# Low halves of the shared weights made by TensorE beside the scan of link 0, and the last scatters awaited by SyncE

### What does this kernel compute?

```python
def _ssm_forward(hidden_states, z, ...):          # hidden_states: ctx, z: layernorm(x)
    x = einsum('ed,bld->bel', in_proj_w, hidden_states)
    u = silu(causal_conv4(x) + conv_b)
    x_dbl = einsum('ke,bel->bkl', x_proj_w, u)    # dt_lo (16), Bm (16), Cm (16)
    delta = softplus(einsum('er,brl->bel', dt_proj_w, dt_lo) + dt_proj_b)
    # per token t and each of 16 states:
    state = state * exp(d_t * A) + (d_t * u_t) * B_t
    y_t   = sum_over_states(state * C_t)
    return swapaxes((y + D * u) * silu(z), 1, 2)

def _moe_forward(x, ...):                         # H 512, 8 experts, top 2
    shared = (silu(x @ sh_gate_w.T) * (x @ sh_up_w.T)) @ sh_down_w.T    # inner size 1408
    out = sum over the two chosen experts e of combine[e] * expert_e(x) # inner size 352
    return out + sigmoid(x @ shared_gate_w.T) * shared

x = x + tanh(g_xattn) * ssm(ctx, layernorm(x))
x = x + tanh(g_ffn) * moe(layernorm(x))
```

### What was edited?

- The low halves of chunks 1 to 10 are made in link 0 by TensorE in 30 blocks of 512 columns, one a unit: the raw block times the fp32 identity, plus the high half times -1/64 of the identity, in one of the two banks of `ps_gu`; ScalarE writes 64 times the sum as fp16. Chunk 0 stays on VectorE.
- These banks held every second pair of decays in link 0. Link 0 now uses the scan of the later links: one pair of banks, each decay in its own instruction, and two scans of 512 columns a unit.
- The high halves, the loads of the raw weights and the stores of the halves move to other units; SyncE reads chunks 0 and 1 back after the B and C rows of link 1. GpSimd waits for fewer readouts in link 0.
- The waits for the last two scatters move from the end of GpSimd's program to the end of SyncE's.
- Some small tiles of the token lists share memory.

```diff
 def extra_in(bb, u):
     if bb == 0:
-        return u % 3 == 0 or u in GATE_UNITS_0
+        return u in GATE_UNITS_0
...
+        LOWS = 3 * (CH - 1)
+        def low_block(c, j):
+            i = c % 2
+            raw = w32[:, i, 512 * j:512 * (j + 1)]
+            if j < 2:
+                return raw, wup[:, i, 512 * j:512 * (j + 1)], wup[:, i, UPW + 512 * j:UPW + 512 * (j + 1)]
+            return raw, wdown[:, i, 0:DNW], wdown[:, i, DNW:2 * DNW]
-        da_bank0 = [ps_01[:], ps_gu[:]]
...
         @block.sync
+            def next_raw(c):
+                after(sp, s["low_ps"], 3 * (c - 2))
+                load_raw(c)
             def store_split(c):
-                sp.wait_ge(s["prep_lo"], c + 1)
+                if c == 0:
+                    sp.wait_ge(s["prep_lo"], 1)
+                else:
+                    sp.wait_ge(s["low_out"], 3 * c)
...
             for u in range(SL):
-                if u % 3 == 0 and 0 < u:
+                if u % 3 == 2 and 2 < u:
                     c = u // 3
+                    if c + 2 < CH:
+                        next_raw(c + 2)
                     store_split(c)
-                    if c + 2 < CH:
-                        load_raw(c + 2)
+            load_xn(1)
+            store_split(CH - 1)
+            store_bc(1)
+            load_bc(1, 0)
+            load_bc(1, 1)
             sp.wait_ge(stored[0], 32 * S_OF[0])
             sp.wait_ge(stored[1], 32 * S_OF[1])
             load_up(0)
             load_up(1)
-            load_xn(1)
-            store_bc(1)
-            load_bc(1, 0)
-            load_bc(1, 1)
...
             sp.wait_ge(s["base_out"], 16 * ET * B)
+            for i in range(2):
+                sp.wait_ge(y_out[i], 16 * ((NT + 1 - i) // 2))

         @block.tensor
                     if bb == 1:
-                        pe.wait_ge(s["scan_done"], SL)
+                        pe.wait_ge(s["low_out"], 3 * (CH - 1))
...
+            def weight_low(n):
+                c, j = 1 + n // 3, n % 3
+                raw, high, low = low_block(c, j)
+                if n == 0:
+                    pe.wait_ge(s["dtv_ok"], ET)
+                    pe.wait_ge(s["const_dve2"], 5)
+                if j == 0:
+                    pe.wait_ge(s["prep_hi"], c + 1)
+                after(pe, s["low_out"], n - 1)
+                pe.matmul(ps_y[n % 2][:], ident[:], raw, start=True, stop=False, skip_group_check=True)
+                pe.matmul(ps_y[n % 2][:], minus16[:], high, start=False, stop=True, skip_group_check=True)\
+                    .then_inc(s["low_ps"], 1)
             for u in range(SL):
+                if 1 <= u <= LOWS:
+                    weight_low(u - 1)
                 y_add(0, u, prod)

         @block.scalar
+            def weight_low_out(n):
+                c, j = 1 + n // 3, n % 3
+                raw, high, low = low_block(c, j)
+                act.wait_ge(s["low_ps"], n + 1)
+                act.activation(low, ps_y[n % 2][:], ACT.Copy, scale=WS).then_inc(s["low_out"], 1)
...
             for u in range(SL):
-                decay_psum(u)
-                if u % 3 == 2 and u // 3 + 1 < CH:
+                decays(0, u)
+                if u >= 3:
+                    weight_low_out(u - 3)
+                if u % 3 == 1 and u // 3 + 1 < CH:
                     split_early(u // 3 + 1)
...
+            weight_low_out(LOWS - 1)

         @block.vector
+            ve.tensor_scalar(minus16[:], ident16[:], -1.0 / WS, None, ALU.mult).then_inc(s["const_dve2"], 1)
...
             for u in range(SL):
-                scan_pair(u)
-                if u % 3 == 0 and u > 0:
-                    split_low(u // 3)
+                scan(0, u, 0)
+                scan(0, u, 1)

         @block.gpsimd
             for i in range(NT - BEHIND, NT):
                 add_rows(i)
-            for i in range(2):
-                pool.wait_ge(y_out[i], 16 * ((NT + 1 - i) // 2))
```

More of the change, by code:

```diff
@@ L181, in program @@
         ident16 = sb("ident16", [P, P], F16)
+        minus16 = sb("minus16", [P, P], F16)
         tri = sb("tri", [P, P], F16)
@@ L228, in program @@
         count = sb("count", [P, E])
-        over = sb("over", [P, E, 2])
+        over, padf = place[:, :, 0:2], place[:, :, 2:4]
         inside = sb("inside", [P, E, 2])
-        padf = sb("padf", [P, E, 2])
         pad_tile = sb("pad_tile", [P, E, 2])
         pad_row = sb("pad_row", [P, E, 2])
-        free_token = sb("free_token", [P, NT])
         listed_w = sb("listed_w", [P, NT])
@@ L238, in program @@
         tid = sb("tid", [P, NT], I32)
+        free_token = tidf
         token = sb("token", [P, TT], I32)
@@ L274, in program @@
         ps = [ps_01[:, 0, :], ps_01[:, 1, :]]
-        names = """consts conv_in win_in const_dve const_act const_dve2 da_zero
+        names = """consts conv_in win_in const_dve const_act const_dve2 ids_ok
             ctx_in xn_in xt_in bn_stats bn_aggr ln1 rstd_ok shift_ok z_ok tz_ok gate_ok inproj xp_ok conv tanh_u u_ok
             xproj_ok xdbl_ok bc_stored dt_ok dtv_ok e1_ok ln_ok x_ok corr_ok delta_ok y_init
-            front_ok da_ready dbu_first dbu_ready scan_done da_n scan_n prod_ready y_pe
+            front_ok dbu_first dbu_ready da_n scan_n prod_ready y_pe
             yg x1_ok mean_ok xc_ok sq_ok var_ok ln2 rs_ok xnorm xh_ok xl_ok logits lg_ok top_ok topi_ok
@@ L282, in program @@
             g_ready u_ready g_used u_used hi_done hlo_done down_done fin_ok base_out
-            prep_hi prep_lo experts_hi experts_lo hot_ok prefix_ok assigned list_ps listed_ok row_ids rank_ok tile_ok hots_ok pads_ok split_w
+            prep_hi low_ps low_out prep_lo experts_hi experts_lo hot_ok prefix_ok assigned list_ps listed_ok row_ids rank_ok tile_ok hots_ok pads_ok split_w
             eg_ready eu_ready egs_done eh_done ehi_done elo_done ht_ps ht_ok edown_done y_ok""".split()
@@ L437, in _ @@
             store_split(0)
-            load_raw(2)
+            next_raw(2)
             store_bc(0)
@@ L932, in softplus_rows @@
                 row_rstd(bb)
[L935 to L942, removed]
             def decays(bb, u):
@@ L949, in decays @@
                 if u == 0:
-                    act.wait_ge(s["lg_ok"], bb)
+                    after(act, s["lg_ok"], bb)
+                    act.wait_ge(s["ids_ok"], 1)
                 for n in range(2):
-                    after(act, s["scan_n"], 2 * (SL * (bb - 1) + u - 1) + n + 1)
+                    after(act, s["scan_n"], 2 * (SL * bb + u - 1) + n + 1)
                     act.activation(ps[n], delta[:, e, :], ACT.Exp, scale=amat[:, e, 2 * t + n:2 * t + n + 1])\
@@ L1243, in injected @@
                     ve.wait_ge(s["dbu_ready"], INJECTS * bb + u)
[L1245 to L1253, removed]
             def scan(bb, u, n):
                 e = u % ET
-                ve.wait_ge(s["da_n"], 2 * (SL * (bb - 1) + u) + n + 1)
+                ve.wait_ge(s["da_n"], 2 * (SL * bb + u) + n + 1)
                 if n == 0:
@@ L1265, in readout @@
                 t, e = u // ET, u % ET
[L1266 to L1269, removed]
+                ve.wait_ge(s["scan_n"], 2 * (SL * bb + u + 1))
                 after(ve, s["y_pe"], SL * bb + u - 1)
@@ L1476, in pad_places @@
                 ve.wait_ge(done, 5)
-                ve.scalar_tensor_tensor(out=over[:], in0=each(full[:]), scalar=-float(P), in1=rank[:, :, 0:2],
+                ve.scalar_tensor_tensor(out=over, in0=each(full[:]), scalar=-float(P), in1=rank[:, :, 0:2],
                                         op0=ALU.mult, op1=ALU.add).then_inc(done, 1)
                 ve.wait_ge(done, 6)
-                ve.scalar_tensor_tensor(out=inside[:], in0=over[:], scalar=0.0,
+                ve.scalar_tensor_tensor(out=inside[:], in0=over, scalar=0.0,
                                         in1=count16[:].rearrange("p (e t) -> p e t", e=E)[:, :, 0:2],
                                         op0=ALU.is_ge, op1=ALU.mult)
-                ve.scalar_tensor_tensor(out=padf[:], in0=over[:], scalar=0.0,
+                ve.scalar_tensor_tensor(out=padf, in0=over, scalar=0.0,
                                         in1=tokenf[:, 0:2].rearrange("p (o t) -> p o t", o=1).broadcast_to([P, E, 2]),
@@ L1486, in pad_places @@
                 ve.wait_ge(done, 7)
-                ve.tensor_tensor(padf[:], each(count[:]), padf[:], ALU.subtract).then_inc(done, 1)
+                ve.tensor_tensor(padf, each(count[:]), padf, ALU.subtract).then_inc(done, 1)
                 ve.wait_ge(done, 8)
-                ve.scalar_tensor_tensor(out=over[:], in0=each(tend[:]), scalar=float(P), in1=padf[:], op0=ALU.mult,
+                ve.scalar_tensor_tensor(out=over, in0=each(tend[:]), scalar=float(P), in1=padf, op0=ALU.mult,
                                         op1=ALU.is_le).then_inc(done, 1)
                 ve.wait_ge(done, 9)
-                ve.tensor_tensor(inside[:], inside[:], over[:], ALU.max).then_inc(done, 1)
```

(9 more changed lines are left out.)

### What did one profiled run look like?

The page is one execution under the profiler, slowest core; times in us unless marked ns, Lnnn a source line. Parts: engine busy times, 40 slices in busy tenths (PEclk is TensorE's granted clock), DMA queues, the critical chain, the costliest instruction groups (busy, mean ns, idle before and its releaser), DMA issues.

```text
span 1146.0 us, 13469 instructions
## 1 busy us (share of the span) xinstructions
PE 1006.7 (88%) x4344; PEld 490.1 (43%) x4345; DVE 817.5 (71%) x1048; ACT 581.6 (51%) x829; POOL 540.4 (47%) x273
## 2 busy tenths in 40 slices
PE   7566567799999999999999999888899899999994
PEld 4122122444444444444444443344344466666662
DVE  6899999789998679999877899933787322222221
ACT  3654343778674737777464876543236222222221
POOL 0376670268892137789025788612001244444432
PEclk8588889589999889999979999998999899999998
DMA  5455532343422335332234433344945577777873
GB/s 191 143 183 187 198 119 101 114 129 126 122 86 80 112 111 184 112 106 95 65 104 149 150 115 111 106 161 149 385 139 163 134 135 133 134 135 136 137 128 37
DMA packets 88224, 154.79 MB, mean 135 GB/s; under 512 B 47521, under 2 KB 48033, under 8 KB 87153
## 3 DMA queue, kind: packets, MB, share of 16 engines
q1 hardware_dynamic: 76848, 120.38, 33.5%
q0 software_dynamic: 11328, 33.82, 13.6%
HBM read 116.43 MB, written 27.53 MB: 126 GB/s over the span
## 4 chain that ended last, share of the span: by engine, by line
PE 63%; DVE 19%; issue 7%; ACT 6%; DMA 3%; POOL 0%; DVEq 0%; SPq 0%; ACTq 0%; POOLq 0%
PE ps_gu L655 13%; PE acc L782 12%; PE acc L596 12%; PE acc L677 8%; PE ps_gu L807 6%; DVE land L1261 5%; DVE land L1250 4%; PE ps L617 2%; DVE land L1271 2%; DVE w L1271 2%; PE ps_gu L565 2%; DVE land L1175 2%; PE ps_gu L581 2%; ACT L995 1%; PE ps L604 1%
## 5 line engine op out<-in xcount | busy, mean ns | idle before, releaser
L1692 POOL TENSOR_TENSOR land<-land 128x1024 f32<-128x1024 f32 x124 | 372.0, 3006 | 213.0 <-DVE land L1235 98.9
L655 PE MATMUL ps_gu<-xh,wup 128*128 128x512 f16 x704 | 219.8, 382 | 17.1 <-ACT mbuf L995 11.5
L1261 DVE TENSOR_TENSOR_SCAN land<-ps,land 128x512 f32<-128x512 f32 x192 | 223.5, 1204 | 0.4
L596 PE MATMUL acc<-w,ident 128*128 128x512 f32 x384 | 186.4, 609 | 8.6 <-DVE w L1271 8.6
L953 ACT ACTIVATE ps<-land,amat 128x512 f32<-128x512 f32 x192 | 129.7, 687 | 109.1 <-DVE land L1261 108.7
L782 PE MATMUL acc<-land,wup 128*128 x936 | 154.7, 316 | 3.9 <-issue 3.9
L655 PE MATMUL ps_gu<-xl,wup 128*128 128x512 f16 x352 | 134.5, 382 | 0.0
L1271 DVE TENSOR_TENSOR w<-land 128x1024 f32<-128x1024 f32 x96 | 129.5, 1349 | 5.9 <-PE acc L596 4.5
L596 PE MATMUL acc<-land,ident 128*128 128x512 f32 x128 | 78.8, 754 | 61.5 <-DVE land L1271 61.4
L655 PEld LDWEIGHTS ps_gu<-xh,wup 128*128 128x128 f16 x704 | 69.2, 98 | 122.6 <-issue 48.8
L1753 POOL DMA_INDIRECT out_rows<-wdown,listed x39 | 62.0, 1590 | 120.5 <-ACT wdown L1030 116.6
(11 more groups left out here) (206 smaller groups left out, 1446.9 us busy)
## 6 DMA issues: line engine op xcount, KB each, us to landing
land<-bc_dram SPq DMA_DIRECT2D x32, 1024.0 KB, 5.9
wup<-up_split SPq DMA_DIRECT2D x44, 512.0 KB, 3.4
w<-w_raw SPq DMA_DIRECT2D x11, 768.0 KB, 5.3
wdown<-down_split SPq DMA_DIRECT2D x32, 256.0 KB, 2.7
land<-x_up POOLq DMA_DIRECT2D x10, 704.0 KB, 8.3
up_split<-wup SPq DMA_DIRECT2D x11, 512.0 KB, 2.7
land<-x_nat SPq DMA_DIRECT2D x4, 1024.0 KB, 4.8
land<-x_t SPq DMA_DIRECT2D x4, 1024.0 KB, 7.3
```

What stands on the lines that cost most here:

```text
L596: last = pe.matmul(acc[:, e, :], ident[:], slots[:, e % 2, n, :], start=False, stop=(n == 1 and u >= SL - ET), skip_group_check=True)
L655: last = pe.matmul(bank[:], wup[:, slot, at:at + P], rhs[:, k, :], start=(n == 0), stop=(n == UPS // 2 - 1), skip_group_check=True)
L1261: ve.tensor_tensor_scan(st[:, e % 2, n, :], ps[n], dbu[:, e % 2, n, :], 0.0, ALU.mult, ALU.add).then_inc(s["scan_n"], 1)
L1692: pool.tensor_tensor(dbu[:, e % 2, :, :], du[:, e:e + 1, :].broadcast_to([P, 2, L]), bc[:, t % 2, 0:2, :], ALU.mult).then_inc(s["dbu_ready ...
```

### What were the times without the change?

| what | before |
|---|---|
| median of 3 runs | 1148.1 us (1145.58 to 1150.6) |
| profiled execution: own time, span | 1147.85 us, 1146.0 us |
| granted TensorE clock over the span | 0.924 |
| busy share of the span: PE, DVE, ACT, POOL | 88%, 71%, 51%, 47% |
| 130 to 170 us (scan of link 0), of 40 us: PE, DVE, ACT, POOL busy | 25.13, 39.76, 17.50, 30.91 us |
| granted clock, 130 to 170 us | 0.83 |
| granted clock, 240 to 280 us (scan of link 1) | 1.00 |

### What happened to the run time?

The kernel now needs 1.0% less time.

| what | before | after |
|---|---|---|
| median | 1145.46 us (10 runs) | 1133.18 us (10 runs) |
| ratio after to before, 95% interval | | 0.9897 [0.9876, 0.9918] |
| profiled execution: own time, span | 1147.85, 1146.0 us | 1132.3, 1130.5 us |
| granted TensorE clock over the span | 0.924 | 0.940 |
| first scan of link 0 starts | 47.01 us | 45.21 us |

The kernel is about 1.0% faster. The two profiled executions differ by 15.5 us: 10.4 us in the scan of link 0, 3.5 us in the tail and 1.8 us ahead of the first scan; the stretches between are alike. The 1.8 us are not the change's: between 20 and 34 us, ahead of the scan, TensorE had a granted clock of 0.78 in the execution after and of 0.62 in that before. Another execution of the changed kernel had 0.63 there and its first scan at 47.27 us.

A forecast was written before the change was run, and what follows sets the result against it. The prediction took the scan of link 0 to be bound by VectorE: 1148.1 - 14 (net off VectorE's path) + 2 (hold-ups by TensorE or ScalarE) - 0.5 (last wait moved) = 1135.5 us, range 1130 to 1144.

The forecast's parts named there:

- the work taken off VectorE: Scan of link 0: ten pairs of low halves leave VectorE, 19.2 us of records, about 18 us of its path.
- The form of the scan: Scan of link 0: two single scans replace each double one, adding 0.13 us a unit, 4.1 us over 32 units.
- What holds VectorE up: Scan of link 0: 2 us allowed for units where nearly full TensorE, or ScalarE with one pair of decay banks, delays VectorE.
- The tail: End of kernel: the last wait's move comes behind the last scatter's issue, worth 0 to 1 us, counted as 0.5.
- The way to slower: Scan of link 0: TensorE stays at 756 ns a record, 32 units end 38 us later, about 1186 us; slower: chance 0.05.

### Why the time fell within the range, and which terms missed

The forecast was 1135.5 us, from 1148.1 us, and the kernel took 1133.18 us. The main cause is the work taken off VectorE. In the scan of link 0 VectorE ran with practically no gap, and ten pairs of low halves of the shared weights lay on its path. With the low halves back on VectorE, and GpSimd kept off them as before, the scan of link 0 took 133.2 us; with them on TensorE and ScalarE it took 119.8 us, and 114.4 us once a transfer that stood in the way was moved. Less the 2.0 us that VectorE waited in the first of these, that is 131.2 - 114.4 = 16.8 us. By the starts of VectorE's instructions in the kernel before a pair took 1.71 us, ten of them 17.1 us. The prediction had worked out 18 us from the durations, less 0.06 us a record for their overlap: this step was right, and its size 1 us too large.

- **The form of the scan: mis-sized.** The prediction gave back 4.1 us, 0.13 us a unit, for two single scans of 1204 ns in place of a double one of 2279 ns. It had taken the overlap of records off the low halves, but not off these pairs. The records of two scans overlap too: two in a row lasted 2.33 us, and from unit to unit it was 3.51 us in either form. The stage with single scans and the low halves on VectorE was 1.0 us longer than before (131.2 against 130.2 us). The timeline of the kernel before and the later links' pairs could have told this (229.50 - 225.99 = 3.51 us there too): the distance between starts counts, not the sum of durations.
- **What holds VectorE up: another cause than named.** The prediction allowed 2 us for TensorE, nearly full, or ScalarE with one pair of banks. The allowance was too small and looked the wrong way: the loss was 5.4 us, and it went with one transfer. In two of the 32 units SyncE issued 1.8 MB of loads ahead of the stores of the halves; the later store took 9.23 and 9.13 us to land, ScalarE waited for it for 3.7 and 3.6 us ahead of the decays, and VectorE for ScalarE. With the 1 MB load issued behind the stores the kernel took 1128.37 us and VectorE's idle time before its scans fell from 5.3 to 0.1 us, with TensorE's and ScalarE's new work unchanged.
- **The tail: mis-sized.** The prediction counted 0.5 us for the move of the waits for the last two scatters from GpSimd to SyncE. It was worth 3.5 us: the stretch from ScalarE's next-to-last output copy to the end was 15.2 to 15.5 us with the waits on SyncE and 18.8 to 19.0 us with them on GpSimd, and with them put back alone the kernel took 1136.31 us beside 1132.76 us. Why a wait costs more on GpSimd stays open.
- **The way to slower did not come.** It had TensorE stay at 756 ns a record, which would have made it the limit of each unit. With more work the records of the readout sum fell to 638 ns, and the granted clock between 100 and 130 us rose from 0.89 to 1.00. TensorE held the chain of waits in two stretches, from 48.9 to 66 us, where its first sum of four records still took 3.38 us, and from 132.8 to 140.3 us behind the second late store; VectorE waited for it in neither.

The sum by what was measured: -16.8 for the low halves, +1.0 for the form, +5.4 for the stores, -3.5 for the tail, -13.9 us. The medians fell by 12.3 us, and the interval of the ratio allows 9.4 to 14.2 us. The forecast, 12.5 us less by its own sum of -14, +2 and -0.5 (1135.6 us; it wrote 1135.5), came near by luck as well, because its misses have opposite signs: 1.2 us too much gained by the low halves, 3 us too much given back for the form, 3.4 us too little for the waits, 3 us too little gained in the tail. And it started from 1148.1 us, the median of three runs, where that of ten is 1145.46 us.

### What carries over to other kernels?

Where an engine runs gap-free, take the price of an instruction from the distance between starts, in the very pattern in which it will run. When a stage gets shorter, look at every buffer that an in-order engine must wait for before its next urgent work, and at what stands ahead of the transfer that frees it: a 1 MB load issued about 1 us ahead of the stores, in two units, cost 5 us here. And moving work off an engine and dropping the wait that kept another engine out of its way belong together; undo them together in an experiment.

### What was not expected of the hardware?

**VectorE and GpSimd hold each other up.** With the low halves on VectorE and an input term of GpSimd beside them, the second half took 2.62 us on average and 0.68 us with GpSimd idle, at the same size. The timeline of that run shows one of them, with the readout behind it, and then GpSimd's terms beside it:

```profile
102.96 1.20 DVE L1289 SCALAR_TENSOR_TENSOR wup<-w,wup 128x1024 f16<-128x1024 f32 x1
104.08 2.84 DVE L1291 SCALAR_TENSOR_TENSOR wdown<-w,wdown 128x512 f16<-128x512 f32 x1
106.84 1.21 DVE L1283 TENSOR_TENSOR land<-land 128x1024 f32<-128x1024 f32 x1
```

```profile
99.62 6.75 POOL L1700 TENSOR_TENSOR land<-land 128x1024 f32<-128x1024 f32 x2
```

GpSimd's second term ends at 106.37 us and the delayed half at 106.92 us, 0.55 us later: it looks as if it began only then. The first half, 1.20 us, is not delayed; instead GpSimd's term, 2.34 us at its shortest, is about 1 us longer. The same is seen in the changed kernel, where the readouts, which have two inputs in SBUF, run beside most of GpSimd's input terms (duration min/median/max):

```profile
L1706 POOL TENSOR_TENSOR land<-land x31: 2336/3385/3406, 45.3 to 156.8; 128x1024 f32<-128x1024 f32 x31
```

In the scan of link 0 there, 26 of these terms began 0.04 to 0.15 us behind a readout and took 3.32 to 3.41 us; the other five, with at most the first 0.2 us of a readout beside them, took 2.34 to 2.35 us. The readouts kept their 1.21 to 1.28 us. The scans, which take one operand from PSUM, stay at 1.20 us. The Trainium skill, page "SBUF — State Buffer", section "Who interferes with whom", says that a VectorE instruction with two SBUF inputs contends with a GpSimd instruction that reads SBUF, and that the order of issue, not the shape of the operation, decides who blocks. The trace agrees: the half behind a GpSimd term went from 0.68 to 2.62 us, and where the readout came first it was the term that grew by 1.0 us.

**A closing wait costs by the engine that holds it.** GpSimd waiting for its own last two scatters made the end 3.5 us later than SyncE waiting for them (tails of 18.8 to 19.0 and of 15.2 to 15.5 us).
